# Last layer's cross attention: 128 stationary rows instead of one in the product that adds the mask

## The diff under test

The product that adds the mask has 128 contraction rows instead of one. Its stationary operand is now a 128x128 bf16 tile whose first row is ones and whose other rows are zeros; its moving operand is the whole mask tile, whose 128 rows are equal. The sum that it adds is the same. VectorE makes the stationary tile with one broadcast copy of the first column of the identity, ahead of the mask rows.

```diff
         if mask is not None:
             mrow = k.tmp("mask_rows", [P, HG, CTX], BF16)
+            only_first = k.tmp("only_first_row", [P, P], BF16)
...
                     if mask is not None:
-                        ins = pe.matmul(bank(u % 4)[:, 0:SC], k.one16[:, :], mrow[0:1, :, :].rearrange("p h n -> p (h n)"),
+                        ins = pe.matmul(bank(u % 4)[:, 0:SC], only_first[:, :], mrow[:, :, :].rearrange("p h n -> p (h n)"),
                                         start=False, stop=True)
...
                 if mask is not None:
+                    dve.tensor_copy(only_first[:, :], k.ident16[:, 0:1].broadcast_to([P, P]))
                     dve.tensor_scalar(mrow[:, :, :], rep(mask[:, :], 1, HG), FAR, -FAR,
                                       ALU.mult, ALU.add).then_inc(S["mask"], 1)
```

## The computation

```python
def _L3_xattn_ref(x, context, context_mask, Wq, Wk, Wv, Wo):
    q = (x @ Wq).reshape(B, N, HEADS, hd).transpose(0, 2, 1, 3)
    k = (context @ Wk).reshape(B, M, HEADS, hd).transpose(0, 2, 1, 3)
    v = (context @ Wv).reshape(B, M, HEADS, hd).transpose(0, 2, 1, 3)
    scores = jnp.einsum('bhid,bhjd->bhij', q, k) * scale
    scores = jnp.where(context_mask[:, None, None, :], scores, max_neg)
    attn = jax.nn.softmax(scores, axis=-1)
    out = jnp.einsum('bhij,bhjd->bhid', attn, v)
    out = out.transpose(0, 2, 1, 3).reshape(B, N, DIM)
    return out @ Wo
...
    x = _layernorm(x + _L3_attn_ref(...), axis=-1)
    x = _layernorm(x + _L3_xattn_ref(x, ctx_768, mask_BxS2_bf1, ...), axis=-1)
    x = _layernorm(x + _L3_ffn_ref(x, ...), axis=-1)
```

## Where the time went without the edit

| | before |
|---|---|
| median of 3 runs | 943.86 us |
| lowest, highest | 943.76, 958.53 us |
| the profiled execution | 943.83 us |
| its span, slowest core (core 7) | 942.0 us |
| spans of the eight cores | 934.9 to 942.0 us |
| mean granted clock of the cores | 0.833 to 0.839 |
| busy share over the span: PE, DVE, ACT, POOL | 75%, 60%, 37%, 34% |
| mask product (L837) | 8 products, 434 ns each, first at 886.5, last at 904.6 us |

### Its profile

One profiled execution on the slowest core, in us unless ns is written; L12 is line 12 of the kernel. 1 busy time (PEld: TensorE's weight loads), 2 busy tenths in 40 slices (PEclk: granted clock), 3 DMA queues, 4 the chain that ended last, 5 costly groups with the idle time before them and its releaser, 6 DMA issues. The chain is left out here.

```text
span 942.0 us, 11713 instructions; the slowest of 8 cores (934.9 to 942.0 us)
## 1 busy us (share of the span) xinstructions
PE 709.1 (75%) x3780; PEld 486.7 (52%) x3780; DVE 561.3 (60%) x1673; ACT 350.5 (37%) x942; POOL 317.8 (34%) x359
## 2 busy tenths in 40 slices
PE   3579999969685967999759945174798598489782
PEld 2345444358573854555539925152577466347441
DVE  1867667445579887688273159837544656482334
ACT  2237666534242225777202331031543122226232
POOL 1554434320136614445155028714100335300120
PEclk9679999979877987999769965586899599599675
DMA  8200000000000006100000050002300020100000
GB/s 208 86 1 2 1 0 1 1 0 1 1 1 0 1 1 189 47 1 1 1 0 1 1 178 1 0 1 90 43 1 2 11 65 28 28 1 2 1 1 6
DMA packets 12608, 23.67 MB, mean 25 GB/s; under 512 B 2452, under 2 KB 10548, under 8 KB 11524
## 3 DMA queue, kind: packets, MB, share of 16 engines
q1 hardware_dynamic: 11812, 21.40, 8.2%
q0 software_dynamic: 736, 1.53, 0.5%
HBM read 20.23 MB, written 2.68 MB: 24 GB/s over the span
## 5 line engine op out<-in xcount | busy, mean ns | idle before, releaser
L294 POOL TENSOR_TENSOR stats<-stats,minus_half 128x4 f32<-128x4 f32 (+2 forms) x45 | 43.5, 982 | 280.8 <-DVE stats L268 204.8
L1018 POOL TENSOR_TENSOR in_L2w<-in_L2w,inv 128x308 f32<-128x308 f32 x72 | 50.3, 699 | 83.0 <-DVE inv L990 80.6
L981 DVE TENSOR_REDUCE nmax<-psum 128x4 f32<-128x308 f32 x72 | 34.1, 473 | 42.7 <-PE psum L833 29.0
L833 PE MATMUL psum<-kblock,qT 128*128 128x308 f32 x144 | 55.1, 469 | 4.0 <-ACT in_L2w L920 1.6
L1693 POOL TENSOR_TENSOR prob<-prob,inv 128x385 f32<-128x385 f32 (+1 forms) x48 | 41.8, 872 | 45.2 <-DVE inv L1673 45.1
L873 PE MATMUL psum<-in_L2w,placed_values 128*32 128x512 f32 (+3 forms) x120 | 52.7, 560 | 0.6 <-ACT in_L2w L936 0.6
L936 ACT ACTIVATE in_L2w<-psum 128x384 f32<-128x384 f32 x72 | 35.7, 500 | 39.7 <-PE psum L846 39.5
L1566 PE MATMUL psum<-QK,XT 128*128 128x385 f32 (+1 forms) x96 | 42.4, 532 | 1.8 <-POOL prob L1687 1.3
L1108 PE MATMUL psum<-h_parts,signs 128*128 128x512 f32 x160 | 39.9, 403 | 0.7 <-ACT XT L434 0.7
L1590 PE MATMUL psum<-pT,in_L2w 128*128 128x512 f32 (+1 forms) x80 | 40.4, 593 | 0.0
L846 PEld LDWEIGHTS psum<-in_const,in_L2w 128*128 128x128 f32 x216 | 26.7, 145 | 22.5 <-issue 10.1
(11 more groups left out here) (575 smaller groups left out, 1946.7 us busy)
## 6 DMA issues: line engine op xcount, KB each, us to landing
in_L2w<-in_L2w_dram SPq DMA_DIRECT2D x2, 2048.0 KB, 12.8
in_L1wi<-in_L1wi_dram SPq DMA_DIRECT2D x1, 2048.0 KB, 9.7
in_L1wo<-in_L1wo_dram SPq DMA_DIRECT2D x1, 2048.0 KB, 16.0
in_L1wi<-b_rows SPq DMA_DIRECT2D x1, 2048.0 KB, 9.7
in_L<-in_L_dram SPq DMA_DIRECT2D x1, 1988.0 KB, 11.9
in_L<-in_L_dram SPq DMA_DIRECT2D x1, 1280.0 KB, 19.7
in_L<-in_L_dram SPq DMA_DIRECT2D x1, 1028.0 KB, 13.9
X<-in_x_dram SPq DMA_DIRECT2D x4, 256.0 KB, 4.8
```

Of the source, the lines that this page charges most:

```text
L294: pool.tensor_tensor(st[j][0:n_rows, 0:tiles, 9], st[j][0:n_rows, 0:tiles, 8], k.half[0:n_rows, 0:tiles], ALU.pow).then_inc(S["ln_rs"], 1)
L833: ins = pe.matmul(bank(u % 4)[:, 0:SC], qT[j][:, t * P:(t + 1) * P], kblock[j][:, HG * hg:HG * hg + HG, :].rearrange("p h n -> p (h n)"), ...
L981: dve.tensor_reduce(nmax[:, u % R, :], bank(u % 4)[:, 0:SC].rearrange("p (h n) -> p h n", n=CTX), AX.X, ALU.max, negate=True).then_inc(S[" ...
L1018: pool.tensor_tensor(prob[:, u % R, :, :], prob[:, u % R, :, :], rep(inv[:, u % R, :], 2, CTX), ALU.mult).then_inc(S["norm"], 1)
```

## On the chip

Faster: a run takes 0.65% less time than it did.

| | before | after |
|---|---|---|
| median of 6 runs | 944.44 us | 938.80 us |
| ratio, 95% interval | | 0.9935 (0.9921 to 0.9950) |
| span of the profiled execution, slowest core (7) | 942.0 us | 937.2 us |
| spans of the eight cores | 934.9 to 942.0 us | 925.1 to 937.2 us |

The account below looks back on a forecast made before the run. The prediction took TensorE at its lower clock (0.50, 1.2 GHz) to bound the kernel here. Copy 0.2 plus other engines 1.5 minus clock gain 8 gave -6.3 us, forecasting 937.5 us, range 934.5 to 942.5 us.

Parts of the forecast that it names:

- the mask product keeps its 434 ns: Mask product of the last cross attention: no instruction is removed, its 308 columns stay, so its duration stays 434 ns.
- the one-row products hold the clock at its lower level: Score stage: one-row products, some 0.36 us in every 1.7 us, keep the granted clock at 0.50; 128 rows should not.
- the clock rises near 891 us instead of 907: Score stage: with 128 rows the clock rises earlier, so 16 us of TensorE work between takes 8 us.
- the place products as a risk: Rival: small place products from 890.3 us hold the clock down too, leaving only the copy, 944.0 us; no separate chance given.
- the 6.3 us forecast: Whole kernel: net gain from 0.2 + 1.5 - 8 = -6.3 us.
- The 1.5 us that the other engines were to take back: Score stage: with TensorE faster, each unit's exponentials, sums and normalising start to bound it, giving back 1.5 us.
- rows of zeros might not count for the clock: Rival: the stationary tile's zero rows hold the clock down as well, leaving 944.0 us; no separate chance given.
- 0.2 us for the added copy: VectorE ahead of the mask rows: the added copy delays the copy into mover, awaited by the first score product, about 0.2 us.
- the time of 937.5 us: Whole kernel: predicted time, range 934.5 to 942.5 us, with chance 0.98 of landing within 2%.

## Afterwards

### Why the prediction was right in its size, and wrong in a step

**What gave the slowest core its time.** The main cause, 2.9 of its 4.8 us, is that a stall of TensorE went away, which stood at each turn from 128-row products to the one-row product and back. It is seen in the distance from one score product to the next, which at the lower clock was 1.70 us with a one-row mask product, 1.70 us with 32 rows, 1.28 us with 128 rows, and 1.69 us with the 128-row product and a one-row product of only two columns behind it. Without any mask product it was 1.07 us. With few rows neither the load of the mask's weights nor that of the next scores runs under the product ahead (0.82 and 0.27 us of idle load path in each unit); with 128 rows both do (0.18 and 0.36 us). Over the eight units, which gained 0.25 to 0.56 us each, this makes the 2.9 us by which the last mask product came earlier on core 7 (19.3 to 16.4 us after the first score product). The Trainium skill, in "TensorEngine Tiling (Array Packing)", section "Key Properties", says that changing the tiling mode drains TensorE. If products of 1 and of 32 rows count as another mode than those of 128, the runs here agree, at 0.42 us a unit; that this is the mechanism was not shown by itself.

The rest of core 7's 4.8 us: from the last mask product to the bitnet part (the last part of the kernel) it took 16.5 us before and 15.2 us after, 1.3 us less, since the clock rose 2.6 us behind the last mask product before and 0.1 us ahead of it after. Some 0.6 us came ahead of the change, as the first score product started at 884.64 instead of 885.25 us; other cores differ there by several microseconds either way. The sum is 2.9 + 1.3 + 0.6 = 4.8 us.

**That the mask product keeps its 434 ns, and with it its cost: wrong.** The prediction priced the product by its duration. The record stayed nearly the same (434 ns before, 466 ns after, at the same clock), but what the product costs is the distance from one score product to the next, and that fell by 0.42 us. The view of waits had shown it ahead of time: 6.6 us of idle load path before the eight one-row loads, ended by "issue". After, the same entry is 1.4 us. The lines are those of before and of after (us in all, times, longest of one):

```profile
PEld psum L837 <- issue: 6.6, 8, 0.8
PEld psum L838 <- issue: 1.4, 8, 0.2
```

**That the one-row products hold the clock at its lower level: right, but not alone.** The prediction took them for 0.36 us in every 1.7 us of the stage. That pace holds only for the first units: where the place products (twelve small fp32 products of 77 rows that set up the values) stand between two score products, the distance was 3.4 us. With the place products moved behind the first six units, the clock rose 4.5 to 6.1 us after the first score product on all eight cores with a 128-row mask product. With a one-row mask product it rose on none before 11.9 us, through ten microseconds of gapless score and one-row products. The 308 columns that pass through the one row do not matter much: with the 128-row product kept and a one-row product of two columns added, seven of eight cores rose only at 19.6 to 20.0 us, and the eighth rose at 4.4 us and fell again at 7.8 us. Whether it is the few rows or the stalls around them that hold the clock was not separated, since every run with few rows had both.

**That the clock rises near 891 us instead of 907, worth 8 us less 1.7: wrong for the core that counts.** This is the step that failed. On the slowest core it rose at 901 us. The prediction named the place products as a risk and gave them no weight in the sum. They are what keeps the low clock on five of eight cores: with them moved behind six units of scores all cores rose early, and the stage, from the first score product to the bitnet part, shrank from 31.6 us to 27.1 to 27.4 us on seven cores. The whole kernel with that move took 936.3 us, 0.9922 of the time before (0.9902 to 0.9943), which is not clear of the 0.9935 without it. On the three cores that rose early in the changed kernel (at 2.8 to 2.9 us) the stage took 25.6 to 25.7 us, some 11 us less than before, more than the 6.3 us forecast; but the time is that of the slowest core, and that was a late one, here and in the run with 1/128 in every row. The 1.5 us that the other engines were to take back looks too large as well: between the late and the early cores the rise lies 13.5 us apart, which at half the time would be 6.75 us, and the stage differed by 6.0 us. By this estimate some 0.7 us was given back.

**That rows of zeros might not count for the clock: no.** With 1/128 in every row four cores rose early and four late, and the median was 938.99 us, against 938.80 us with zeros.

**0.2 us for the added copy: too high.** It delayed the first score product by 0.08 us.

So the time of 937.5 us was missed by 1.3 us, well within its range, and that was in part luck: a gain of 2.9 us from the loads that was not seen and 0.6 us of an earlier start stood in for much of one from the clock that came to 1.3 us instead of 6.5 (8 less 1.5).

**What stays open.** Why a given core rises at 2.8 or at 16.3 us after the same work is not settled. One thing goes with it. In the two traces with a 128-row mask product and the place products in their old place (zeros, and 1/128 in every row), the clock had fallen to its lower level some time before the first score product: 7.31 to 7.45 or 8.94 to 9.25 us before it on the seven cores that rose early, and 7.47 to 7.65 us before it on the nine that rose late. No run varied this time. Nor is it settled why no core rose early without any mask product (earliest 13.0 us), where the place products start 3.2 us after the first score product instead of 4.0.

### What to carry to other kernels

Price a small TensorE product by the distance between the products around it, not by its own duration: here, at the lower clock, a one-row product between 128-row products cost 0.63 us a unit, of which only 0.21 us was left once it used all 128 rows. An idle load path that is ended by "issue", ahead of a product of another row count, is the sign to look for. Where a gain depends on the clock and the metric is the slowest of eight cores, take the gain of the core that rises last.

### What the runs showed of the hardware that was not expected

- 32 stationary rows cost the same as one (1.70 us a unit), and adding two columns through one row to the 128-row form (1.28 us) brings the unit to 1.69 us.
- A weight load of 128 rows ran under a product of 128 rows in the same rows of the array (load at 886.57, product until about 887.1 us). The Trainium skill, in "TensorE: Matmul & The Clock Gate", section "Part 3: Packing small matmuls", says in its list of what overlaps that a load overlaps a running product only when its row group differs, though its account of the mechanism also names a background weight buffer as a way. The traces here decide against the first as a general rule.
- TensorE shown as busy all the time is not enough to raise the clock: 16 us of it on core 7 after, and 10 us of score and one-row products alone, stayed at 0.50. Nor is it enough to keep it: with the place products moved and a one-row mask product, the clock of one core fell from 1.00 to 0.50 at 898.0 us, and with the two-column product that of another at 901.6 us, both with PE shown busy without a gap.
- An idle gap that one core's clock did not survive was survived by seven: 0.7 us in the run with 128 rows and the place products moved, at the same place on all eight cores.
